# Input transfers, FFN weight loads, the clip of the FFN's inner levels and the order of work in an attention and FFN kernel

## The diff under test

The input of a batch (x transposed, context transposed, x) is laid side by side on the host and comes in one transfer for each batch: two ahead of the loop, and then one in each step, three batches ahead of the batch whose scratch is stored. W1 and W2 are issued in step 4 of the queue's loop, the small vectors come in one transfer with the biases, in step 5. The clip of the FFN's levels moves from GpSimd to VectorE, with its lower bound left out (relu gives no negative value). The pieces of all five loops stand in another order, some in another step, and the pieces share the three small PSUM banks differently. Cut to its core:

```diff
-BANK = {"h0": 2, "wo": 1, "mx": 0, "h1": 1, "qk": 2, "xqT": 0, "av": 1, "v": 2, "y": 1, "attnT": 2, "rows": 0}
+BANK = {"rows": 1, "y": 2, "xqT": 0, "h0": 0, "av": 1, "qk": 2, "attnT": 1, "h1": 1, "wo": 0, "w0": 1,
+        "w1": 1, "v": 2, "mx": 0}
...
         def _(sp):
...
+            def load(b):
+                sp.dma_start(x_in[:, b, :], xin[:, b, :]).then_inc(x_loaded[b], 16)
...
-            load(0, ("xT", "ctxT"))
+            load(0)
             sp.dma_start(wkv[:, :], wkv_d).then_inc(wkv_loaded, 16)
             place_pads()
-            load(1, ("xT", "ctxT", "x"))
-            load(2, ("xT", "ctxT", "x"))
-            sp.dma_start(w1[:, :, :], w1_d).then_inc(w_loaded[0], 16)
-            sp.dma_start(w2[:, :, :], w2_d).then_inc(w_loaded[1], 16)
-            load(3, ("xT", "ctxT", "x"))
...
-            load(4, ("xT", "ctxT", "x"))
+            load(1)
             for s in range(BATCH + 8):
-                at(s - 1, store_k_hi)
-                at(s - 1, store_lo)
-                at(s - 3, place_maxima)
-                at(s - 1, fetch_keys, 0)
-                at(s - 1, fetch_queries, 0)
+                if s == 5:
+                    load_late()
+                at(s - 4, fetch_keys, 1)
+                at(s - 4, fetch_queries, 1)
+                at(s - 5, place_maxima)
+                if s == 4:
+                    load_ffn(0)
+                at(s - 3, store_q_hi)
                 at(s - 8, store)
-                at(s, store_q_hi)
-                at(s - 1, fetch_keys, 1)
-                at(s - 1, fetch_queries, 1)
+                at(s - 3, store_lo)
+                at(s - 3, store_k_hi)
+                if s == 4:
+                    load_ffn(1)
+                at(s, load_further)
+                at(s - 3, fetch_queries, 0)
+                at(s - 3, fetch_keys, 0)
...
         def _(pool):
...
-            for s in range(BATCH + 7):
-                at(s - 7, clip_h, 0)
-                at(s - 6, norm2)
+            for s in range(BATCH + 5):
                 at(s, norm)
-                at(s - 7, clip_h, 1)
-                at(s - 7, output_bias)
-                at(s - 4, residual_bias)
-                at(s - 1, rotate)
+                at(s - 3, residual_bias)
+                at(s, rotate)
+                at(s - 4, norm2)
+                at(s - 5, output_bias)
...
         def _(act):
...
             for s in range(BATCH + 5):
-                at(s - 5, copy_xqT)
                 at(s - 3, exponentials, 1)
-                at(s - 4, copy_attnT)
+                at(s - 5, relu, 1)
+                at(s - 3, exponentials, 2)
+                at(s - 2, place_values)
+                at(s - 3, exponentials, 3)
                 at(s, split_high)
-                at(s - 3, exponentials, 2)
-                at(s - 5, relu, 0)
-                at(s - 3, exponentials, 3)
-                at(s - 5, relu, 1)
+                at(s - 4, copy_xqT)
                 at(s - 3, copy_av)
                 at(s - 2, exponentials, 0)
-                at(s - 2, place_values)
+                at(s - 4, relu, 0)
+                at(s - 3, copy_attnT)
...
         def _(dve):
...
+            def clip_h(b, half):
+                r = b % 2
+                fs = slice(4 * half, 4 * half + 4)
+                need(dve, relu_done, 2 * b + half + 1)
+                need(dve, y_in_psum, b - 1)
+                dve.tensor_scalar(hq[:, r, fs, :], h_i[:, r, fs, :], HMAX, None, ALU.min).then_inc(hq_ready, 1)
```

More of the change, by code:

```diff
@@ L35 @@
 ATTN_HEAD = [STRIP_HEAD[3 * r + s][i] for s in range(3) for r in range(3) if 3 * r + s < 8 for i in range(4)]
-LOADS = ((0, 1), (1, 2), (2, 4), (4, 8), (8, 16))
-LATE = 6
-BANK = {"h0": 2, "wo": 1, "mx": 0, "h1": 1, "qk": 2, "xqT": 0, "av": 1, "v": 2, "y": 1, "attnT": 2, "rows": 0}
+EARLY, LATE = 2, 2
+BANK = {"rows": 1, "y": 2, "xqT": 0, "h0": 0, "av": 1, "qk": 2, "attnT": 1, "h1": 1, "wo": 0, "w0": 1,
+        "w1": 1, "v": 2, "mx": 0}
 def bcast(ap, axis, n):
@@ L58, in need, with xattn_ffn_kernel @@
         eng.wait_ge(sem, value)
-def xattn_ffn_kernel(nc, x, xT, ctxT, pos, wq_d, wkv_d, wout_d, bout_d, w1_d, b1_d, w2_d, b2_d, s1_d, s2_d, out_d):
+def xattn_ffn_kernel(nc, xin, pos, wq_d, wkv_d, wout_d, w1_d, w2_d, vecs_d, out_d):
     stack = ExitStack()
@@ L81, in xattn_ffn_kernel @@
         wout = sb("wout", [128, DC, DIM])
-        bout = sb("bout", [128, DIM])
-        b2 = sb("b2", [128, DIM])
+        vecs = sb("vecs", [128, 2 * DIM + FC + 2])
+        bout, b2 = vecs[:, 0:DIM], vecs[:, DIM:2 * DIM]
+        b1, s_act = vecs[:, 2 * DIM:2 * DIM + FC], vecs[:, 2 * DIM + FC:]
         b2i = sb("b2i", [128, DIM], I32)
         b2q = sb("b2q", [128, DIM])
-        b1 = sb("b1", [128, FC])
         b1i = sb("b1i", [128, FC], I32)
@@ L96, in xattn_ffn_kernel @@
         wmax_row = w_i[0][0:2, 0:256].bitcast(F32)
-        s_act = sb("s_act", [128, 2])
         s_sq = sb("s_sq", [128, 1])
@@ L109, in xattn_ffn_kernel @@
         n_ang = BATCH * 4
-        x_all = sb("x_all", [128, BATCH, DIM])
-        xT_all = sb("xT_all", [128, BATCH, DC, TOK])
-        ctxT_all = sb("ctxT_all", [128, BATCH, CTX])
+        x_in = sb("x_in", [128, BATCH, 2 * DIM + CTX])
+        xT_all = x_in[:, :, 0:DIM].rearrange("p b (c t) -> p b c t", c=DC)
+        ctxT_all = x_in[:, :, DIM:DIM + CTX]
+        x_all = x_in[:, :, DIM + CTX:]
         pos_sb = sb("pos_sb", [128, BATCH, 2])
@@ L163, in xattn_ffn_kernel @@
         ps_misc = [psum(f"ps_misc{n}", 512) for n in range(3)]
-        x_loaded = sems("x_loaded", len(LOADS))
-        xT_loaded = sems("xT_loaded", len(LOADS))
-        ctx_loaded = sems("ctx_loaded", len(LOADS))
+        x_loaded = sems("x_loaded", BATCH)
         wq_loaded = sem("wq_loaded")
@@ L244, in xattn_ffn_kernel @@
         w_flat = [w1[:, :, :].rearrange("p c f -> p (c f)"), w2[:, :, :].rearrange("p f d -> p (f d)")]
[L246 to L252, removed]
         def turn(b, ring):
@@ L259, in _, with load_further, load_ffn, load_late @@
         def _(sp):
[L260 to L266, removed]
+            def load(b):
+                sp.dma_start(x_in[:, b, :], xin[:, b, :]).then_inc(x_loaded[b], 16)
+            def load_further(b):
+                if b >= EARLY:
+                    load(b)
+            def load_ffn(n):
+                sp.dma_start((w1, w2)[n][:, :, :], (w1_d, w2_d)[n]).then_inc(w_loaded[n], 16)
+            def load_late():
+                sp.dma_start(wout[:, :, :], wout_d).then_inc(late_loaded, 16)
+                sp.dma_start(vecs[:, :], vecs_d).then_inc(late_loaded, 16)
             def place_pads():
@@ L331, in _ @@
             sp.dma_start(wq[:, :, :], wq_d).then_inc(wq_loaded, 16)
-            load(0, ("xT", "ctxT"))
+            load(0)
             sp.dma_start(wkv[:, :], wkv_d).then_inc(wkv_loaded, 16)
             place_pads()
-            load(1, ("xT", "ctxT", "x"))
-            load(2, ("xT", "ctxT", "x"))
-            sp.dma_start(w1[:, :, :], w1_d).then_inc(w_loaded[0], 16)
-            sp.dma_start(w2[:, :, :], w2_d).then_inc(w_loaded[1], 16)
-            load(3, ("xT", "ctxT", "x"))
[L340 to L343, removed]
-            load(4, ("xT", "ctxT", "x"))
-            for s in range(BATCH + 8):
-                at(s - 1, store_k_hi)
-                at(s - 1, store_lo)
-                at(s - 3, place_maxima)
-                at(s - 1, fetch_keys, 0)
-                at(s - 1, fetch_queries, 0)
-                at(s - 8, store)
-                at(s, store_q_hi)
-                at(s - 1, fetch_keys, 1)
-                at(s - 1, fetch_queries, 1)
+            load(1)
+            for s in range(BATCH + 8):
+                if s == 5:
[6 more added lines that the diff above has]
+                at(s - 3, store_q_hi)
+                at(s - 8, store)
+                at(s - 3, store_lo)
[5 more added lines that the diff above has]
+                at(s - 3, fetch_keys, 0)
             for r in range(2):
@@ L385, in residual_bias @@
                     pool.wait_ge(late_loaded, 16 * LATE)
-                landed(pool, x_loaded, b)
+                pool.wait_ge(x_loaded[b], 16)
                 need(pool, x2_ready, b - 1)
-                pool.tensor_tensor(x_b[:, b % 2, :], x_all[:, b, :], bout[:, :], ALU.add).then_inc(x_b_ready, 1)
+                pool.tensor_tensor(x_b[:, b % 2, :], x_all[:, b, :], bout, ALU.add).then_inc(x_b_ready, 1)
             def norm2(b):
@@ L402, in output_bias @@
                 pool.tensor_tensor(x2_b[:, r, :], x2[:, r, :], b2q[:, :], ALU.add).then_inc(x2_b_ready, 1)
[L404 to L409, removed]
             pool.memset(ident[:, :], 0.0).then_inc(id_ready, 1)
@@ L483, in _ @@
             act.dma_start(pos_sb[:, :, :], pos).then_inc(pos_loaded, 16)
-            act.dma_start(x_all[:, 0:1, :], x[:, 0:1, :]).then_inc(x_loaded[0], 16)
             act.wait_ge(id_ready, 2)
@@ L565, in spread_maxima @@
                 dve.wait_ge(wmax_in_psum, 1)
```

(91 more changed lines are left out.)

## What the kernel has to compute

```python
def layer(x, ctx, pos, Wq, Wkv, Wout, bout, W1, b1, W2, b2, s1, s2):
    q = rope(layernorm(x) @ Wq, pos)              # 32 heads of 8
    k, v = split(ctx @ Wkv); k = rope(k, pos)
    w = softmax(q @ k.T / sqrt(8))
    x = x + (w @ v) @ Wout + bout
    n = layernorm(x)
    xq = clip(round(n / s1), -8, 7) * s1
    W1q, W2q = fake_quant(W, max(abs(W)) / 7, -8, 7)      # for each W
    h = xq @ W1q.T + b1q
    hq = clip(round(relu(h) / s2), 0, 15) * s2
    return x + hq @ W2q.T + b2q
```

## Baseline

| | before |
|---|---|
| median of two runs | 266.6 us (264.79 to 268.4) |
| profiled execution, its own time | 264.92 us |
| its span in the profile | 263.1 us |
| busy: TensorE / VectorE / ScalarE / GpSimd | 196.3 / 184.7 / 148.3 / 132.6 us |
| DMA traffic | 41.15 MB, mean 156 GB/s |

### Profiler output for the unedited kernel

One profiled execution on the slowest core, in us unless ns is written; L12 is line 12 of the kernel. 1 busy time (PEld: TensorE's weight loads), 2 busy tenths in 40 slices (PEclk: granted clock), 3 DMA queues, 4 the chain that ended last, 5 costly groups with the idle time before them and its releaser, 6 DMA issues.

```text
span 263.1 us, 7456 instructions
## 1 busy us (share of the span) xinstructions
PE 196.3 (75%) x2822; PEld 150.9 (57%) x2822; DVE 184.7 (70%) x362; ACT 148.3 (56%) x309; POOL 132.6 (50%) x153
## 2 busy tenths in 40 slices
PE   4450054869989898889898889889798789985452
PEld 2330032557767677767676667667686567764341
DVE  4794019896999888888788869887778959534310
ACT  4010002242666777766767687768586787975540
POOL 1531004221145666758484949493936628457455
PEclk9975557756999999999999999999999999999975
DMA  7899584583446362645453755444663650010000
GB/s 221 274 385 411 188 277 125 168 261 99 138 146 204 82 208 88 197 138 167 151 171 127 221 164 184 153 151 123 185 202 103 206 182 25 23 41 2 22 22 20
DMA packets 37668, 41.15 MB, mean 156 GB/s; under 512 B 3072, under 2 KB 35968, under 8 KB 37120
## 3 DMA queue, kind: packets, MB, share of 16 engines
q1 hardware_dynamic: 37344, 40.52, 47.0%
q10 hardware_dynamic: 288, 0.15, 0.2%
HBM read 25.19 MB, written 15.20 MB: 154 GB/s over the span
## 4 chain that ended last, share of the span: by engine, by line
issue 35%; POOL 26%; DVE 13%; DMA 11%; PE 10%; SPq 2%; ACT 1%; POOLq 1%; DVEq 0%
POOL hq L409 11%; PE ps_misc L741 6%; DMA scr<-T_lo 6%; POOL rot L381 5%; DVE mx L635 5%; POOL x_b L402 4%; DVE by_sin L620 4%; POOL x_b L388 3%; POOL rstd L394 2%; DMA out_dram<-y 2%; PE ps_max L741 2%; SPq L314 1%; DMA q_stack<-scr 1%; DMA pos_sb<-in_fside_BxSx_dram 1%; PE ps_av L741 1%
## 5 line engine op out<-in xcount | busy, mean ns | idle before, releaser
L409 POOL TENSOR_SCALAR hq<-h_i 128x512 bf16<-128x512 int16 x32 | 61.4, 1920 | 67.5 <-ACT h_i L479 66.3
L635 DVE TENSOR_REDUCE mx<-ps_max 128x8 f32<-128x1024 f32 x64 | 77.6, 1213 | 21.8 <-PE ps_max L741 21.7
L451 ACT ACTIVATE expo<-ps_exp 128x1024 f32<-128x1024 f32 x64 | 65.8, 1029 | 21.5 <-PE ps_exp L741 20.1
L479 ACT ACTIVATE h_i<-ps_misc,b1q,relu_scale 128x128 int16<-128x128 f32 x128 | 48.4, 475 | 4.1 <-PE ps_misc L741 4.1
L741 PE MATMUL ps_exp<-q_stack,k_stack 32*128 32x128 f32 x512 | 43.1, 287 | 6.3 <-DMA q_stack<-mxT 5.0
L741 PE MATMUL ps_max<-k_stack,q_stack 32*128 32x128 bf16 x512 | 27.0, 224 | 22.5 <-DMA q_stack<-scr 16.3
L741 PEld LDWEIGHTS ps_exp<-q_stack,k_stack 32*128 32x128 f32 x512 | 34.1, 189 | 13.9 <-DMA q_stack<-mxT 6.9
L741 PEld LDWEIGHTS ps_max<-k_stack,q_stack 32*128 32x128 bf16 x512 | 15.9, 95 | 35.9 <-DMA q_stack<-scr 16.7
L381 POOL TENSOR_TENSOR rot<-by_cos,by_sin 128x512 f32<-128x512 f32 x16 | 20.3, 1271 | 30.9 <-DVE by_cos L611 29.3
L435 ACT CAST T_hi<-ps_misc 128x512 fp32r<-128x512 f32 x16 | 9.4, 588 | 45.5 <-PE ps_misc L741 45.4
L741 PE MATMUL ps_av<-expo,v_strip 128*32 128x128 f32 x1024 | 32.2, 279 | 0.0
(11 more groups left out here) (93 smaller groups left out, 278.4 us busy)
## 6 DMA issues: line engine op xcount, KB each, us to landing
scr<-T_hi SPq DMA_DIRECT2D x32, 256.0 KB, 3.4
k_stack<-scr SPq DMA_DIRECT2D x32, 256.0 KB, 2.9
q_stack<-scr SPq DMA_DIRECT2D x32, 256.0 KB, 3.1
scr<-T_lo SPq DMA_DIRECT2D x16, 256.0 KB, 4.3
w<-in_L_ffn_W_dram SPq DMA_DIRECT2D x2, 1024.0 KB, 9.6
out_dram<-y SPq DMA_DIRECT2D x16, 128.0 KB, 2.9
xT_all<-in_xT_dram SPq DMA_DIRECT2D x1, 1024.0 KB, 10.7
x_all<-in_x_dram SPq DMA_DIRECT2D x1, 1024.0 KB, 12.9
```

The lines of the kernel that those rows point to most:

```text
L409: pool.tensor_scalar(hq[:, r, fs, :], h_i[:, r, fs, :], 0.0, HMAX, ALU.max, ALU.min).then_inc(hq_ready, 1)
L451: act.activation(expo[:, b % 2, u, :], ps_exp[:, :], ACT.Exp, scale=SCALE).then_inc(exp_done, 1)
L479: ins = act.activation(h_i[:, r, f, :], ps_misc[BANK[("h0", "h1")[half]]][:, 128 * c:128 * c + 128], ACT.Relu, bias=b1q[:, f:f + 1], scale ...
L635: dve.tensor_reduce(out=out[:, 2 * (u % 2):2 * (u % 2) + 2, 4 * (u // 2):4 * (u // 2) + 4], in_=ps_max[:, :].rearrange("p (j g k) -> p j g ...
```

## Timing with the edit

Faster: a run takes 9.4% less time than it did.

The changed kernel takes 242.45 us (median of 11 runs, 240.14 to 244.99) beside 266.67 us for the kernel before (10 runs, 264.79 to 269.43). The ratio is 0.9065, with a 95% interval of 0.902 to 0.911. Medians here take in every execution listed, while ratios compare only the executions that are not in a kernel's slower state; one execution of the changed kernel more, at 247.32 us and a lower granted clock of TensorE, is in neither.

What follows compares the result with a forecast made beforehand. The prediction took a loop through GpSimd's fixed order, not the busiest engine, to bound the steady stretch. It summed 266.6 - 11 (steady turns) - 6 (start) - 8 (end) = 241.6, and predicted 242 us, range 231 to 257.

Steps and rivals of the forecast that it cites:

- the sum of 241.6 us: Whole kernel: 266.6 us less 11 in the steady stretch, 6 at the start and 8 at the end.
- its three terms: Forecast savings: 11 us from shorter steady turns, 6 us at the start, some 8 us at the end.
- A loop through GpSimd sets the turn, and the clips are on it: Steady stretch: waits through GpSimd's fixed order repeat every 12.54 us, with two clips of 1.92 us each in the turn.
- The turn falls to the load of TensorE and VectorE: Steady stretch: turn falls to about 11.5 us, saving 1.0 us over some 11 turns, 11 us in all.
- The clip itself: Clip on VectorE: estimated at 0.4 us for 512 columns, 0.8 us a batch.
- The start gives 6 us: Start: sending bulk inputs and FFN weights later was expected to give 6 us back, part of the gain returning.
- The gross term: Start: first scratch store sits on the chain 11.79 us, against 3.18 us for one in the steady stretch.
- The reason given for the return: Start: part of the gain returns since batch 1's stores now queue behind the weights; no separate size given.
- Shorter turns in the drain and one stage less save 8 us: End: five draining turns still hold GpSimd's clips; shorter turns and a stage taken out of the pipeline save some 8 us.
- The strongest way to the other side: VectorE's clips wait in line, delaying maxima; turn near 12.7 us, start gains nothing, time 270 us; chance of slower 0.07.

## Looking back

### Why the prediction was right, and where a step of it missed

The main cause of the measured 24 us is that the two clips of the FFN's levels, 1.92 us each, left GpSimd's fixed order, through which the loop ran that set the turn. With the clip alone put back on GpSimd, in the places where the new order leaves that engine idle, the changed kernel took 261.98 us in place of 242.45. With the clip alone moved to VectorE, the kernel before took 251.44 us beside 266.89. So the clip is worth 12 to 15 us in the old order (by the ratio and by the medians; the ratio's interval allows 7 to 18) and 18 to 20 in the new one. That the sum of 241.6 us came so near to 242.45 is in part luck: two of its three terms came out otherwise than they were argued.

1. *A loop through GpSimd sets the turn, and the clips are on it.* Shown. A turn is the time from one batch to the next. The chain of waits before holds the first clip of 1.92 us in most turns of 12.54 us; from 142 to 161 us it leaves GpSimd for the stores of the scratch and of an output, while the turn stays the same. The loop closes through the relu: behind the rotation GpSimd waits up to 3.9 us a turn for it before the next clip. With the clip put back in the changed kernel one of 1.93 us stands there again and the turn is 12.1 us; without it the changed kernel's chain has no piece of GpSimd in the steady stretch.

2. *The turn falls to the load of TensorE and VectorE, about 11.5 us, and not by the clips' 3.84 us.* Right, and a little better. The mean turn is 11.20 us beside 12.45, and nine of them save 11.3 us. The forecast was 11 us, as 1.0 us in each of some 11 turns; that the two products meet is luck. TensorE was busy 21.89 of 25 us, 11.0 us a turn of 12.54; it is now busy 23.92 of 25 us, 10.7 us a turn of 11.20, so the turn cannot fall much further without less work there. The clip itself was put too high: 0.29 us a half in place of 0.4. The Trainium skill, in "VectorE: DVE Perf Modes", section "Side-by-side: where the cycles go for N=2048 bf16", gives four elements a cycle at 0.96 GHz for 16-bit operands in SBUF and some 158 cycles of start. By that page I estimate (128 + 158) / 0.96 = 298 ns for 512 columns; the trace has 281 to 297 ns in the changed kernel.

3. *The start gives 6 us, after a part is returned because the second batch's stores queue behind the weights.* The gross term was right: the first low-part store fell from 11.79 to 2.22 us, and with all transfers ahead of the loop again it took 11.32 us and the kernel 249.5 us. The net depends on where one looks: 12.5 us at the first output (89.78 to 77.30 us), 3.3 us at the seventh batch's split of its rotated rows into a high and a low part (91.04 to 87.72 us), 5 to 7 us in the kernel's time. The reason given for the return is only part of it. In the changed kernel's timeline TensorE does wait for the second batch's queries, which come behind the weights:

```profile
34.43 0.61 PE L734 MATMUL ps_max<-k_stack,q_stack 32*128 32x128 bf16 x8 [3.28 <-DMA q_stack<-scr]
```

   Yet the third batch is still ahead by 7.5 us at its split (43.58 to 36.12), and the sixth by 1.8 us only (77.74 to 75.94). The difference goes in three turns of 12.3, 13.1 and 14.5 us, which took 10.3, 13.9 and 10.0 us before. From 33.11 us, ahead of the first of them, the chain of waits holds 4.18 us for the placing of the maxima, and then VectorE's preparation of the weights and scales, in line between the maxima of the scores; VectorE is busy 24.79 of the 27 us from 53 to 80 us. In the third of these turns TensorE's granted clock is 0.88, where it was 1.00 before. How much each of these takes was not tried, so the cause of the return stays open.

4. *Shorter turns in the drain and one stage less save 8 us.* The size came out (7.3 us from the last batch's split to the last output), but not by shorter turns. Seven outputs came in this stretch before and six after the change; each took 8.2 us before (57.35 / 7) and 8.3 us after (50.07 / 6). The batch less in flight does not give the gain by itself either: with the clip put back on GpSimd in the changed kernel and six outputs still, the stretch took 59.6 us, in an execution 1.4 us longer than that kernel's median. With the clip alone moved in the old order, and seven outputs, it took 51.5 and 53.0 us, in two places for the clip. So the clip's move shortens this stretch, and how the 7.3 us divide stays open. One thing that was left out is TensorE's clock, granted at 2.4 GHz (1.00) or 1.2 GHz (0.50): its mean was 1.00, 0.71 and 0.50 in the last three stretches of the changed kernel (211.3 to 221.5, to 232.2 and to 241.0 us) and 1.00, 0.88 and 0.69 in those of the kernel before (234.3 to 244.2, to 253.0 and to 262.0 us).

5. *The strongest way to the other side: VectorE, with the clips in its order, holds up the maxima.* It did not happen in the changed kernel, but it is real. With the second half of the clip ahead of the second maxima, where it meets GpSimd's rotation, the half took 1.37 us and TensorE waited 1.35 us for the maxima. Two of the turns in that kernel took 11.97 us with this wait and a granted clock of 1.00, four took 13.3 to 13.8 us with a mean clock of 0.87 to 0.89, and the kernel took 260.35 us; with the half behind the second maxima it took 251.44 us. One line of the order made the difference.

What is left between 251.44 us (clip alone, well placed) and 242.45 us is the transfers, 5 to 7 us by the changed kernel with the transfers put ahead of the loop again (249.5 us), and the rest of the order by subtraction. The order by itself was not tried.

### What to carry to other kernels

Where engines run in fixed orders, look for the loop that comes back once a turn on the chain of waits: an engine that is busy half the time can set the turn by the place of its longest piece. Once such a piece moves to another engine, the turn falls to the next load, not by the piece. Place it where the engine that shares its memory path is idle, and check its duration in every turn, not the mean alone.

### What the runs showed of the hardware

With the clip alone moved and its second half beside GpSimd's rotation, a clip of 128x512 int16 to bf16 on VectorE takes 0.27 to 0.29 us apart from it and 1.37 us when it starts 0.05 us behind the rotation's 128x512 f32 addition, as in eight turns. It then ends 0.15 us after that addition, which itself takes 1.27 us as ever. When the clip starts first (96.79 us, the addition at 96.88), it takes 0.28 us and the addition 1.33. So here the one that starts later takes longer. The Trainium skill, in "GPSIMD Engine Reference", section "Specifications", says that GpSimd shares its SBUF interfaces with VectorE and that they contend when VectorE's instruction uses both ports or has two SBUF inputs; this trace agrees in that the clip, with one SBUF input, waited 1.1 us; that it uses both ports no run here shows.

In the same kernel one idle stretch of 1.35 us in an otherwise busy turn was followed by a lower granted clock of TensorE (a mean of 0.84 over the 4 us that hold it and 0.73 over the next 4). Eight matmuls of the FFN's second projection then took 1.75 us in place of 1.05, so there a wait of VectorE was paid for a second time on TensorE. In two whole turns the same idle stretch left the clock at 1.00, so it does not decide this alone; what else does was not tried.
